# Feed-forward kernel on eight cores: the seven products of the gate and up group ahead of each down stage stand before the stage's first products

## What was changed

At each of the six places where a down stage opens (`opens`: group d q 0 0), TensorE runs m5, m2, m6 and m7 of the gate and up group before it first, then m4 and m3 of the opening down group and m4 and m3 of the second down group, and only then m1 of the opening group. The special order and split wait of the opening group's m3 and m4 go; its m4 waits for all hidden values up to g 8q+7. VectorE finishes g 8q+8 with the second of its two hidden products first, then the seed of the opening group, then the first hidden product; the sums u4, u3 and u1 move from before that group's seed to behind the finish of g 8q+7 and its mixing. Down groups get a staging buffer of their own (`tdb`) for the copy of m4's bank.

```diff
--- before.py
+++ after.py
@@ -163,6 +163,11 @@
 
 def is_g(x):
     return XS[x][0] == "g"
+
+
+def opens(x):
+
+    return not is_g(x) and XS[x][2] == 0 and XS[x][3] == 0
 
 
 def g_of(x):
@@ -283,6 +288,7 @@
     wrow = A("wrow", [128, 2048], BF16, R4 + 12288)
     s2b = A("s2b", [128, 512], F32, R4 + 16384)
     tgb = A("tgb", [128, 512], F32, R4 + 18432)
+    tdb = A("tdb", [128, 512], F32, R4 + 12288)
     s1b = A("s1b", [128, 512], F32, R7)
     silu_t = [s2b, tgb]
     bn6r = A("bn6r", [128, 192], F32, R4 + 16384)
@@ -772,10 +778,8 @@
                               start=(first and c == 0), stop=(c == 7), skip_group_check=True)
             return mm
 
-        def d_product(bk, rows, moving, first, last_wait=None):
+        def d_product(bk, rows, moving, first):
             for i in range(4):
-                if i == 3 and last_wait is not None:
-                    t.wait_ge(*last_wait)
                 mm = t.matmul(bk, rows(i), moving[:, i * 512:(i + 1) * 512],
                               start=(first and i == 0), stop=(i == 3), skip_group_check=True)
             return mm
@@ -826,24 +830,13 @@
                 return
             _, q, u, p = XS[x]
 
-            def m3():
-                row_free(x)
-                t.wait_ge(v_u3, 2 * q + u + 1)
-                d_product(b1, lambda i: chunk(q, i, 0, p), u3.ap(), True).then_inc(p_m3, 1)
-
-            def m4():
-                up_free(x)
-                t.wait_ge(v_u4, 2 * q + u + 1)
-                d_product(b2, lambda i: chunk(q, 4 + i, 1, p), u4.ap(), True,
-                          (v_a, 16 * q + 16)).then_inc(p_m4, 1)
-
-            if u == 0 and p == 0:
-                t.wait_ge(v_a, 16 * q + 14)
-                m3()
-                m4()
-            else:
-                m4()
-                m3()
+            t.wait_ge(v_a, 16 * q + 16)
+            up_free(x)
+            t.wait_ge(v_u4, 2 * q + u + 1)
+            d_product(b2, lambda i: chunk(q, 4 + i, 1, p), u4.ap(), True).then_inc(p_m4, 1)
+            row_free(x)
+            t.wait_ge(v_u3, 2 * q + u + 1)
+            d_product(b1, lambda i: chunk(q, i, 0, p), u3.ap(), True).then_inc(p_m3, 1)
 
         def m1(x):
             _, _, b3, _ = banks_of(x)
@@ -890,7 +883,14 @@
         plain(5)
         m1(0)
         for x in range(1, NX):
-            m43(x)
+            if opens(x):
+                m5267(x - 1)
+                m43(x)
+                m43(x + 1)
+                m1(x)
+                continue
+            if not opens(x - 1):
+                m43(x)
             m5267(x - 1)
             m1(x)
         m5267(NX - 1)
@@ -1280,7 +1280,7 @@
                 v.wait_ge(v_e, g_of(x - 2) + 1)
             elif x > 1:
                 v.wait_ge(v_o, 4 * d_of(x - 2) + 3)
-            v.tensor_tensor(b3, tgb.ap(), b1, ALU.add).then_inc(v_seed, 1)
+            v.tensor_tensor(b3, tgb.ap() if is_g(x) else tdb.ap(), b1, ALU.add).then_inc(v_seed, 1)
 
         def finish_g(x):
             _, _, b3, b4 = banks_of(x)
@@ -1294,6 +1294,14 @@
             v.tensor_tensor(s1b.ap(), b3, s2b.ap(), ALU.subtract).then_inc(v_e, 1)
             if freed(j):
                 v.wait_ge(p_m7, freed(j))
+            if x + 1 < NX and opens(x + 1):
+                v.wait_ge(v_e, g + 1)
+                v.wait_ge(a_g1, g + 1)
+                v.tensor_tensor(a_sb.ap()[:, at + 512:at + 1024], tgb.ap(), s1b.ap(), ALU.mult).then_inc(v_a, 1)
+                seed(x + 1)
+                v.wait_ge(a_g0, g + 1)
+                v.tensor_tensor(a_sb.ap()[:, at:at + 512], s2b.ap(), b4, ALU.mult).then_inc(v_a, 1)
+                return
             v.wait_ge(a_g0, g + 1)
             v.tensor_tensor(a_sb.ap()[:, at:at + 512], s2b.ap(), b4, ALU.mult).then_inc(v_a, 1)
             v.wait_ge(v_e, g + 1)
@@ -1364,12 +1372,13 @@
             e = XS[x]
             if is_g(x):
                 sum1(x)
-                if x + 1 < NX and not is_g(x + 1):
-                    unit4(XS[x + 1][1], 0)
-                    unit3(XS[x + 1][1], 0)
                 seed(x)
                 sums52(x)
                 sums76(x)
+            elif opens(x):
+                finish_g(x - 1)
+                unit67(e[1], 0)
+                continue
             else:
                 _, q, u, p = e
                 if p == 0:
@@ -1377,8 +1386,6 @@
                 if p == 3 and u == 0:
                     unit4(q, 1)
                 seed(x)
-                if p == 0 and u == 0:
-                    unit67(q, 0)
                 if p == 3 and u == 0:
                     unit3(q, 1)
             if is_g(x - 1):
@@ -1386,6 +1393,10 @@
                 j = XS[x - 1][1]
                 if j < 48 and j % 8 >= 4:
                     mix_rows(j)
+                if x + 1 < NX and opens(x + 1):
+                    unit4(XS[x + 1][1], 0)
+                    unit3(XS[x + 1][1], 0)
+                    unit1(XS[x + 1][1], 0)
             else:
                 finish_d(x - 1)
             if not is_g(x) and e[2] == 1 and e[3] == 0:
@@ -1615,17 +1626,22 @@
                 a.wait_ge(v_a, 4)
             else:
                 a.wait_ge(v_seed, x)
+            if not is_g(x):
+                a.copy(tdb.ap(), b2).then_inc(a_t, 1)
+                return
             if x == 1:
                 a.wait_ge(v_a, 6)
             elif x > 1 and is_g(x - 2):
                 a.wait_ge(v_a, 2 * XS[x - 2][1] + 2)
+            elif x > 1:
+                a.wait_ge(v_a, 16 * XS[x - 2][1] + 18)
             a.copy(tgb.ap(), b2).then_inc(a_t, 1)
 
         def second_seed(x):
             _, _, b3, b4 = banks_of(x)
             a.wait_ge(p_m1, x + 1)
             if x > 1 and is_g(x - 2):
-                a.wait_ge(v_a, 2 * XS[x - 2][1] + 1)
+                a.wait_ge(v_a, 2 * XS[x - 2][1] + 2)
             elif x > 1:
                 a.wait_ge(v_o, 4 * d_of(x - 2) + 4)
             a.copy(b4, b3).then_inc(a_c, 1)
@@ -1636,7 +1652,7 @@
             a.wait_ge(p_m5, x + 1)
             a.wait_ge(v_a, 2 * XS[x][1])
             a.copy(s1b.ap(), b1).then_inc(a_s1, 1)
-            a.wait_ge(v_seed, min(x + 2, NX))
+            a.wait_ge(v_seed, x + 1 if x + 1 < NX and opens(x + 1) else min(x + 2, NX))
             a.activation(tgb.ap(), b1, AF.Silu).then_inc(a_g1, 1)
             a.wait_ge(p_m2, x + 1)
             a.copy(s2b.ap(), b2).then_inc(a_s2, 1)
@@ -1648,7 +1664,14 @@
         silu(5)
         second_seed(0)
         for x in range(1, NX):
-            seed_part(x)
+            if opens(x):
+                finish_g(x - 1)
+                seed_part(x)
+                seed_part(x + 1)
+                second_seed(x)
+                continue
+            if not opens(x - 1):
+                seed_part(x)
             if is_g(x - 1):
                 finish_g(x - 1)
             second_seed(x)
```

## The program it belongs to

```python
def _L0_attn_ref(x, Wq, Wk, Wv, Wo):
    # sliding window of 1024 keys plus 4 sink keys, 16 heads on 4 key/value heads
    ...
    return y @ Wo.T

def _L0_ffn_ref(h_shard, w_gate_up, w_down):
    gate_up = jnp.einsum('bsh,oh->bso', h_shard, w_gate_up)
    gate, up = jnp.split(gate_up, 2, axis=-1)
    h = jax.nn.silu(gate) * up
    return jnp.einsum('bsi,hi->bsh', h, w_down)

x = L0_attn_x                                   # (4, 2048, 2048) f32
x = x + _layernorm(_L0_attn_ref(_layernorm(x), Wq, Wk, Wv, Wo))
x = x + _layernorm(_L0_ffn_ref(_layernorm(x), w_gate_up, w_down))   # 8192 inner columns
```

## Where the time went without the edit

| | |
|---|---|
| time, median of 3 runs | 1685.55 us (1684.89 to 1686.29) |
| profiled execution, its own time | 1690.18 us |
| its span, slowest core (core 7) | 1688.6 us |
| spans of the 8 cores, 0 to 7 | 1683.8, 1679.6, 1683.5, 1679.3, 1681.8, 1686.0, 1684.2, 1688.6 us |
| TensorE (PE) busy | 1640.1 us, 97% |
| VectorE (DVE) busy | 1051.9 us, 62% |
| ScalarE (ACT) busy | 582.1 us, 34% |
| granted TensorE clock, mean of core 7 | 0.997 |
| PE at L779 idle for the L1300 product, core 0 | 4.7 us, 6 times, longest 2.1 |
| PE at L779 idle for the L1300 product, core 5 | 3.6 us, 6 times, longest 2.1 |

### Profiler output for the unedited kernel

One profiled execution on the slowest core, in us unless ns is written; L12 is line 12 of the kernel. 1 busy time (PEld: TensorE's weight loads), 2 busy tenths in 40 slices (PEclk: granted clock), 3 DMA queues, 4 the chain that ended last, 5 costly groups with the idle time before them and its releaser, 6 DMA issues.

```text
span 1688.6 us, 24398 instructions; the slowest of 8 cores (1679.3 to 1688.6 us)
## 1 busy us (share of the span) xinstructions
PE 1640.1 (97%) x7848; PEld 752.2 (45%) x7848; DVE 1051.9 (62%) x1508; ACT 582.1 (34%) x946; POOL 124.1 (7%) x238
## 2 busy tenths in 40 slices
PE   4999999999999999999999999999999999999997
PEld 1544444444444444444444444444444444444443
DVE  4966555546674676576567557656856775655357
ACT  2643777756641222221222222122222212222014
POOL 0000100000000001000100000010000000000000
PEclk9999999999999999999999999999999999999999
DMA  9854753124396636644652645364364527454964
GB/s 242 234 78 63 123 78 51 26 53 133 108 198 103 94 51 101 99 78 73 100 97 54 110 90 94 57 107 93 60 116 80 96 51 125 77 99 76 223 165 161
DMA packets 42602, 173.75 MB, mean 103 GB/s; under 512 B 4848, under 2 KB 4976, under 8 KB 37488
## 3 DMA queue, kind: packets, MB, share of 16 engines
q0 software_dynamic: 33408, 121.65, 43.6%
q1 hardware_dynamic: 9072, 50.53, 9.1%
HBM read 277.02 MB, written 16.78 MB: 174 GB/s over the span
## 4 chain that ended last, share of the span: by engine, by line
PE 88%; DMA 4%; DVE 4%; issue 2%; ACT 1%; POOL 0%; DVEq 0%; ACTq 0%; POOLq 0%; SPq 0%
PE ps L771 39%; PE ps L779 17%; PE ps L903 6%; PE ps L705 5%; PE ps L694 5%; PE ps L547 4%; PE ps L532 3%; DMA wpair<-wd_pe 3%; PE ps L741 2%; PE ps L669 2%; PE ps L640 2%; DMA xt<-x_tiles 1%; PE ps L524 1%; DMA wvb<-wv_pe 1%; PE ps L680 0%
## 5 line engine op out<-in xcount | busy, mean ns | idle before, releaser
L771 PE MATMUL ps<-h,wrow 128*128 128x512 f16 x976 | 222.3, 381 | 0.0
L771 PE MATMUL ps<-f,wpair 128*128 128x512 f16 x976 | 220.6, 379 | 0.0
L771 PE MATMUL ps<-h,wpair 128*128 128x512 f16 x976 | 220.6, 379 | 0.0
L1209 DVE TENSOR_TENSOR wrow<-wpair 128x2048 bf16<-128x2048 bf16 x61 | 74.7, 1224 | 127.3 <-PE ps L771 127.3
L1283 DVE TENSOR_TENSOR ps<-tgb,ps 128x512 f32<-128x512 f32 x109 | 75.6, 694 | 118.5 <-PE ps L771 76.4
L771 PEld LDWEIGHTS ps<-h,wrow 128*128 128x128 bf16 x976 | 95.5, 98 | 115.9 <-issue 2.4
L771 PEld LDWEIGHTS ps<-f,wpair 128*128 128x128 bf16 x976 | 95.5, 98 | 115.2
L771 PEld LDWEIGHTS ps<-h,wpair 128*128 128x128 bf16 x976 | 95.5, 98 | 115.2
L1631 ACT COPY ps<-ps 128x512 f32<-128x512 f32 x109 | 62.2, 571 | 241.6 <-PE ps L779 186.0
L501 POOL DMA_DIRECT2D wpair<-wgu_pe x128 | 68.7, 545 | 828.1 <-PE ps L771 356.3
L705 PE MATMUL ps<-wob,qyh 128*128 128x512 bf16 x512 | 119.1, 379 | 1.0 <-DVE qyh L1145 1.0
(11 more groups left out here) (181 smaller groups left out, 2083.4 us busy)
## 6 DMA issues: line engine op xcount, KB each, us to landing
wpair<-wgu_pe POOLq DMA_DIRECT2D x128, 512.0 KB, 8.1
wpair<-wd_pe POOLq DMA_DIRECT2D x64, 512.0 KB, 7.3
xt<-x_tiles SPq DMA_DIRECT2D x15, 1024.0 KB, 8.2
wqp<-wq_pe POOLq DMA_DIRECT2D x16, 512.0 KB, 6.0
wob<-wo_t POOLq DMA_DIRECT2D x16, 512.0 KB, 11.9
xo<-x_tiles SPq DMA_DIRECT2D x8, 1024.0 KB, 6.6
x2s<-row SPq DMA_DIRECT2D x8, 1024.0 KB, 8.8
x2r<-x2s SPq DMA_DIRECT2D x8, 1024.0 KB, 27.8
```

Of the source, the lines that this page charges most:

```text
L771: mm = t.matmul(bk, weights[:, c * 128:(c + 1) * 128], moving(c), start=(first and c == 0), stop=(c == 7), skip_group_check=True)
L1209: v.tensor_tensor(wrow.ap(), p.ap()[:, 1024:3072], _ap(p, 0, [[4096, 128], [3072, 2], [1, 1024]]), ALU.add).then_inc(v_p52, 1)
```

## Measured

The kernel needs nearly the same time, 0.29% less.

| | before | after |
|---|---|---|
| time, median of paired runs | 1685.9 us | 1680.66 us |
| ratio of after to before | | 0.9971, 95% interval 0.9961 to 0.9981 |
| profiled execution: slowest span | 1688.6 us (core 7) | 1680.0 us (core 0) |
| profiled execution: mean of the eight spans | 1683.3 us | 1677.0 us |
| VectorE busy on the slowest core | 1051.9 us | 1051.9 us |

The kernel is 0.3% faster: 5.2 us by the medians, 4.9 us by the ratio. The medians are over all executions, the few among them in which the cores of one die ran at a lower clock and took 40 to 340 us longer, while the ratios leave these out, so kernels that lie close together are compared by their ratios. The forecast was 1681.0 us.

A forecast was written before the change was run, and what follows sets the result against it. TensorE was taken to bound the kernel; core 7 would lose 7.5 + 0.7 - 0.6 = 7.6 us, but the slowest core's profiled maximum only 5.6, of which 4.6 was taken, giving 1681.0 us, range 1678.5 to 1684.3 us.

The forecast's parts named there:

- the waits on the last hidden product: TensorE before the opening down groups, core 7: 7.5 us of waits go, as 32 matmuls of 6.93 us come between.
- the wait for the gate and up group's seed: TensorE on core 7: 0.7 us goes, as the weight-bound sums leave the place in front of the seed.
- 0 to 0.3 us of new wait: TensorE at m1 of the opening group, waiting for its seed: at each of six places, 0.6 us together.
- four steps of 0.7 us: VectorE from m7 to the opening seed: about 2.8 us, with hand-overs 3.1 to 3.4, covered by 3.45 us.
- VectorE's queue would be just empty: VectorE at m7 of the gate and up group: behind finish and mixing it has three sums of 1.23 us.
- a queue late by its three sums: Slower path: sums still queued at m7, TensorE waits 3.5 us at six places, about 1699 us; slower by over 0.2%: 0.07.
- core 7 would lose 7.6 us of its time: Core 7's whole time: 7.5 + 0.7 - 0.6 = 7.6 us less, leaving it near 1681.0 us.
- core 5 only 3.0 (3.6 less 0.6): Core 5, at 1686.0 us, loses only 3.6 us of waits and would stand near 1683.0 us.
- the profiled maximum would fall by 5.6 us: Slowest core's profiled span: falls by about 5.6 us, with core 5 near 1683.0 us afterwards.
- the deduction for unprofiled runs: Unprofiled runs sit lower and probably waited less, so 4.6 us of the 5.6 us is taken.

## Review

### Why the prediction was right in its outcome, and which of its terms were not

Main cause. In the stage in which gate and up groups alternate with down groups, the kernel before lost 2.2 to 11.1 us per core, 5.3 us in the mean of the eight cores, nearly all of it at the six places where a down stage opens. Not the amount of work, but the arrival of weights caused it: VectorE's queue runs in order, and two sums of weights that land late (u4 and u3) stood in it ahead of the next gate and up group's seed and weight sums and ahead of the finish of g 8q+7, the last group whose hidden values the down stage reads. TensorE meanwhile had only the 8 matmuls of m1 and 7 short ones to do, 3.2 us, before it needed that finish. The chain that ended last on core 7 of the kernel before shows it in figures. Its third and its fifth place (start, length):

```profile
879.48 8.48 DMA wpair<-wd_pe
...
895.30 0.38 PE ps L779
...
1172.76 7.46 DMA wpair<-wd_pe
...
1187.57 0.38 PE ps L779
```

The waiting matmul starts 7.34 and 7.35 us after the weights have landed (895.30 - 887.96 and 1187.57 - 1180.22), and the transfer that was 1.02 us longer goes with a gap that was 1.01 us longer (1.72 against 0.71 us).

Three runs isolate the cause. With the two sums computed from data already on the chip, at their old places, and the wait for the weights moved to the third sum (u1), the kernel took 1681.28 us and the mean stage 856.7 us (before 861.6, after the change 856.2). With one sum moved behind the seed and the other behind the weight sums, TensorE's order untouched, it took 1682.14 us, the stage 858.0. With the changed kernel's order of TensorE and the two sums put back in front of the seed, it took 1681.81 us, the stage 856.6. The kernel before takes 1685.9 us, the change 1680.66; as ratios to the kernel before, the three runs and the change are 0.9972, 0.9978, 0.9972 and 0.9971. So the change cures one fault twice: it takes the wait out of the queue's critical part, and it puts 32 other matmuls where the late result was needed. The first alone brings 3.6 of the 5.3 us of the stage, the second alone 5.0, and the two do not add up.

The Trainium skill, "Trainium Architecture — The Big Picture", section "Inside one NeuronCore", says that each engine has an instruction stream of its own and that they meet only through semaphores. The trace agrees in what follows from it: on core 7 of the kernel before VectorE stood 1.64 us at a transfer, until 741.34 us, for u3, although both inputs of the seed behind it were there by 736 us, and TensorE's wait for the hidden product, further back in the same queue, ended at 748.52 us, 7 us later.

The forecast was that the waits on the last hidden product, 7.5 us on core 7, would all go, as 32 matmuls of 6.93 us come in front of its reader. Right: none is left, and the slack there is 5.5 us.

It was that the wait for the gate and up group's seed, 0.7 us, would go because the weight-bound sums leave the place in front of it. Right, and it needs that part of the change: with the sums put back in front of the seed a wait of this kind was there again, 0.9 us on the worst core (core 2), 0.2 us on core 7.

It was that 0 to 0.3 us of new wait would arise at each of six places, since the opening seed would come 3.1 to 3.4 us after the last product of the gate and up group, under a cover of 3.45 us. The wait measured is 0.00, but by less margin than the forecast had: with the second down group's m4 and m3 put behind the matmul that needs the seed, which halves the cover to 1.73 us, the kernel took 1691.06 us and TensorE waited 1.72 us each time, so the chain is 3.45 us long. The forecast put four steps of 0.7 us, 2.8, and 0.3 to 0.6 us of hand-overs. The rows of that run's core 0 have 0.34 us from the matmul pace's end to VectorE's start (749.67 against 749.33), 2.97 us from that start to the seed's end, of which 0.17 us is VectorE's wait for its own earlier result, and 0.14 us to the matmul. That there is no wait after the change is thus right by a hair: the forecast put the chain at 3.1 to 3.4 us, and it equals the cover.

It was that VectorE's queue would be just empty when the gate and up group's last product ends, since a queue late by its three sums would cost about 3.5 us at each place. Right: the last of the three ended 0.5 us before VectorE's next operation, which waited for TensorE (747.99 and 748.45 us on core 7).

It was that core 7 would lose 7.6 us of its time, core 5 only 3.0 (3.6 less 0.6), and that core 5 would then be the slowest, near 1683.0 us. These terms were mis-sized, and this is the step of the forecast that failed. The stage shortened by 11.1 us on core 7 and by 6.7 us on core 5, and the slowest span afterwards is core 0's. Three things were missing.

First, an idle time in the rows starts at the recorded end of a matmul, and that record is 379 ns long where the pace is 216, so each wait costs 0.16 us more than its row. By start times the six gaps on core 7 are 2.12, 1.97, 1.72, 1.43, 0.71 and 0.49 us, 8.4 in sum against the 7.5 that the waits name. The matmuls right behind them start up to 0.045 us late, 0.13 us in sum, and the wait at the seed is 0.9 us against the 0.7 named.

Second, the clock. After the first and longest of these gaps, TensorE of core 7 ran at half clock. Its timeline in the kernel before, and the granted clock of three stretches (column PEclk, behind TensorE's busy time):

```profile
595.29 1.67 PE L779 MATMUL ps<-u,a_sb 128*128 128x512 bf16 x7
598.92 0.38 PE L779 MATMUL ps<-u,a_sb 128*128 128x512 bf16 x1 [1.96 <-DVE a_sb L1300]
599.15 5.30 PE L771 MATMUL ps<-h,wrow 128*128 128x512 f16 x16
604.29 3.62 PE L771 MATMUL ps<-h,wpair 128*128 128x512 f16 x16
```

```profile
590.00:597.00 7.00, 6.97 (x33) 1.00 0.24 33
600.00:603.00 3.00, 3.00 (x9) 0.50 0.95 115
603.00:610.00 7.00, 7.00 (x34) 1.00 0.02 3
```

Sixteen matmuls took 5.30 us there and 3.62 us in the next product: 1.7 us more, by a granted clock of 0.50 (1.2 GHz) after 1.96 us of idle time. The start-to-start distance of eight of them was 0.43 us, against 0.216 otherwise. The Trainium skill, "TensorE: Matmul & The Clock Gate", section "Wait — 56ns, not 53.3ns?", gives 426.7 and 215.7 ns for 512 columns at the two clocks; the trace agrees. The same happened on core 5 (16 matmuls in 5.14 us). Cores 0 and 6 had idle times of the same length at this place and kept the full clock, and with TensorE waiting 1.56 us at each of six places on eight cores (the run with the cover halved) it was not seen; why the clock fell on two cores and not on the other two stays open. After the change the stage holds no stretch below full clock on any core. Together, 8.4 + 0.13 + 0.9 + 1.7 = 11.1 us, which is what core 7 lost.

Third, what stands before the feed-forward part differs between cores and between executions: the first feed-forward matmul comes 484.0 to 488.9 us after a core's start in the profiled execution after, and 484.9 to 488.4 us in the one before. (The attention part thus ends there, and not near 600 us as the description of the kernel has it; near 595 to 600 us lies the first of the six places.) On core 5 it came 1.8 us earlier than before, on core 0 2.5 us later. Once the stage is equally long everywhere, the core with the longest lead-in is the slowest; there it was core 0, at 488.9 us.

The forecast was, last, that the profiled maximum would fall by 5.6 us, and that unprofiled runs, which lose less, would show 4.6 of it. The profiled maximum fell by 8.6 us and the time by 5.2. So the fall of the maximum was put 3.0 us too low and the deduction for unprofiled runs, a guess of 1.0 us, 2.4 us too low (8.6 - 5.2 = 3.4), and the two errors nearly cancel. That the answer of 1681.0 us came within 0.4 us of the measured 1680.66 is luck; that it is faster, and by some 5 us, is not. The guess had the right sign: the mean of the eight spans fell by 6.3 us between the two profiled executions (1683.3 to 1677.0), but by 3.8 us between the means of the unprofiled ones (1681.1 for the kernel before, beside the experiments, to 1677.3), while the median of their slowest spans fell by 5.3 us (1684.3 to 1679.0). The time follows the slowest core, whose loss is neither the mean loss nor that of the one core whose page was read.

### What to carry to other kernels

Where an engine's queue runs in order, look for an operation that waits for a transfer ahead of operations whose inputs are there, and ask what stands behind it: moving two sums, one of them behind one operation and the other behind four, brought two thirds of what the change took out of the stage (3.6 of 5.3 us), without touching the engine that waits. When other work is placed in front of a reader as cover, measure the covered chain from the last producer's start to the reader's start, in start times, hand-overs included, since four steps of 0.7 us and a guess for the hand-overs came out 0.05 to 0.35 us short here. The cover that is left has no slack, so an operation added to that chain would be expected to cost its length six times, which no run here tried. And read a stage's loss on all cores, as the length of the stage between two instructions that both kernels have.

### What the runs showed of the hardware

- A wait of 2 us can cost TensorE more than itself, as the clock may fall behind it: on two of the eight cores of the kernel before the granted clock was 0.50 after idle times of 1.96 and 2.08 us, and core 7 lost 1.7 us by it. Two other cores kept the full clock after 2.08 us.
- With no wait in its way TensorE held 0.2158 us per matmul of 512 columns on all eight cores at once, at a granted clock of 1.00, over the 856 us of the stage.
- From the start of the first matmul behind a product to VectorE's first operation on that product: 0.34 us; from the end of VectorE's operation to the waiting matmul: 0.14 us.
